# Picking four slots of each layer's first chunk by matmul instead of gathering them

## What was changed

The last four slots of each layer's first chunk are picked as well, as a batch of their own with two pairs, ahead of the second chunk's picks. GpSimd gathers 19 slots there. `amount` and `groups` give the slots and pairs of a batch; the counters that semaphores are compared with take the smaller first batch into account, and the message of the first chunk waits for its picks too.

```diff
     ALL_PICKS = [8, 8, 5, 6]
+    FIRST_PICKS = [4, 4, 4, 4]
...
+    def amount(layer, trip, b):
+        return (FIRST_PICKS if whole(trip, b) else ALL_PICKS)[layer]
+
+    def groups(layer, trip, b):
+        return -(-amount(layer, trip, b) // 2)
...
-                        for s in range(C if whole(trip, b) else C - ALL_PICKS[layer]):
+                        for s in range(C - amount(layer, trip, b)):
                             nc.gpsimd.indirect_dma_start(
...
             def message(layer, trip, b):
...
-                if not whole(trip, b):
-                    v.wait_ge(s_filled, places_before(layer, trip, b) + PLACES[layer])
+                v.wait_ge(s_filled, places_filled(layer, trip, b))
...
             def lead_chunk(layer, trip, b):
-                nxt = following(trip, b)
+                nxt, own, last = following(trip, b), groups(layer, trip, b), is_last(trip, b)
                 if whole(trip, b):
-                    bits(layer, *nxt)
-                    for j in range(4):
-                        select(layer, *nxt, j)
+                    bits(layer, trip, b)
+                    select(layer, trip, b, 0)
+                    select(layer, trip, b, 1)
                     if layer == 1:
                         v.wait_ge(s_rel2, 16)
                         link(weight_parts(rel2, rel2_sb, 0, 2 * BANK))
-                    unfold(layer, *nxt, 0)
-                    unfold(layer, *nxt, 1)
...
+                if not last:
                     bits(layer, *nxt)
                     select(layer, *nxt, 0)
-                if not whole(trip, b):
-                    unfold(layer, trip, b, 2)
...
+                unfold(layer, trip, b, own - 2)
+                if not last:
                     select(layer, *nxt, 1)
...
+                unfold(layer, trip, b, own - 1)
+                if not last:
                     select(layer, *nxt, 2)
+                if whole(trip, b) and layer == 1:
+                    weight_parts(rel2, rel2_sb, 2 * BANK, 2 * BANK).then_inc(s_wparts, 1)
+                elif whole(trip, b):
+                    link(weight_parts(self3, sw_sb, 0, D))
+                    weight_parts(rel3, rel3_sb, 0, R3 * D).then_inc(s_wparts, 1)
                 message(layer, trip, b)
...
             def beside_rel(layer, trip, b):
                 nxt = following(trip, b)
...
+                def run_batch(batch, after):
+                    if after:
+                        replicate_rel(layer, *after)
+                    for q in range(groups(layer, *batch)):
+                        turn_rel(layer, *batch, q)
+                        ahead = (*batch, q + 1) if q + 1 < groups(layer, *batch) else (*after, 0) if after else None
+                        if ahead:
+                            pick_rel(layer, *ahead)
+                        multiply_rel(layer, *batch, q)
+
                 if whole(trip, b):
...
+                    replicate_rel(layer, trip, b)
+                    pick_rel(layer, trip, b, 0)
+                    run_batch((trip, b), nxt)
+                if nxt:
+                    run_batch(nxt, following(*nxt))
```

More of the change, by code:

```diff
@@ L61, in gnn_stack @@
     HOT_PAIRS = 4
-    PLACES = [-(-k // 2) for k in ALL_PICKS]
+    PLACES, FIRST_PLACES = ([-(-k // 2) for k in picks] for picks in (ALL_PICKS, FIRST_PICKS))
     PICKED_CHUNKS = 2 * PAIRS - 1
@@ L90, in rows_in, with is_last, picked_from @@
     def rows_in(layer, trip, b):
-        before = sum((C - k) * PAIRS + (0 if b else k) for k in ALL_PICKS[:layer])
-        some, extra = C - ALL_PICKS[layer], (0 if b else ALL_PICKS[layer])
-        return 16 * (some * trip + (some + extra + before))
+        before = sum((C - k) * PAIRS + (0 if b else k - f)
+                     for k, f in zip(ALL_PICKS[:layer], FIRST_PICKS))
+        some = C - ALL_PICKS[layer]
+        rest = 0 if b else ALL_PICKS[layer] - FIRST_PICKS[layer]
+        return 16 * (some * trip + (some + rest + before))
+    def is_last(trip, b):
+        return isinstance(trip, int) and (trip, b) == (PAIRS - 1, 1)
+    def amount(layer, trip, b):
+        return (FIRST_PICKS if whole(trip, b) else ALL_PICKS)[layer]
+    def groups(layer, trip, b):
+        return -(-amount(layer, trip, b) // 2)
+    def picked_from(layer, trip, b):
+        return trip * (2 * C) + ((b + 1) * C - amount(layer, trip, b))
     assert all(sum(s) == COLS and len(s) == NG and max(s) == G for s in SIZES) and COLS == 25 and PLACES[:2] == [4, 4] and FOLD == 4 and max(ALL_PICKS) <= 8 and ROWS_OF_COLS * P <= 2048
@@ L255, in gnn_stack, with rel_out @@
         rel_turned = psA[:, 3 * BANK:3 * BANK + 2 * P].rearrange("p (s e) -> p s e", s=2)
-        def rel_out(layer, b, i):
-            odd = (b * ALL_PICKS[layer] + i) % 2
+        def rel_out(layer, trip, b, i):
+            odd = ((1 if whole(trip, b) else b) * ALL_PICKS[layer] + i) % 2
             if layer == 2:
@@ L261, in rel_out, with together @@
             return psB[:, (2 + odd) * BANK:(3 + odd) * BANK]
-        def together(layer, q):
-            return min(2, ALL_PICKS[layer] - 2 * q)
+        def together(layer, trip, b, q):
+            return min(2, amount(layer, trip, b) - 2 * q)
         hist = psA[:, 3 * BANK:3 * BANK + 2 * HC]
@@ L401, in following, with counted @@
         def following(trip, b):
-            if isinstance(trip, int) and trip == PAIRS - 1 and b == 1:
+            if is_last(trip, b):
                 return None
             return (trip, 1) if b == 0 else (trip + 1, 0)
+        def counted(first, each, base, layer, trip, b):
+            done = sum(first[l] + each[l] * PICKED_CHUNKS for l in range(base, layer))
+            if whole(trip, b):
+                return done
+            return 2 * each[layer] * trip + (each[layer] * (b - 1) + first[layer] + done)
@@ L425, in gnn_stack, with slots_put, places_freed @@
+        def slots_put(layer, trip, b):
+            return rel_slots(layer, trip, b) + amount(layer, trip, b)
+        def places_freed(before, layer, trip, b, q, base):
+            if whole(trip, b):
+                earlier = PLACES[layer - 1] if layer > base else 0
+            else:
+                earlier = FIRST_PLACES[layer] if isinstance(trip, int) and (trip, b) == (0, 1) else PLACES[layer]
+            return before - earlier + min(q + 1, earlier)
         LEVELS = {2: 4, 3: 3}
         def levels_before(layer, trip, b):
-            k = LEVELS[layer] * ALL_PICKS[layer]
@@ L429, in levels_before @@
-            return 2 * k * trip + (k * (b - 1) + (layer - 2) * LEVELS[2] * ALL_PICKS[2] * PICKED_CHUNKS)
+            leveled = [[LEVELS.get(l, 0) * k for l, k in enumerate(picks)] for picks in (FIRST_PICKS, ALL_PICKS)]
+            return counted(*leveled, 2, layer, trip, b)
         def some(count):
@@ L638, in copy_turned @@
                 def copy_turned(trip, b, q):
-                    n = together(layer, q)
+                    n = together(layer, trip, b, q)
                     act.wait_ge(s_rturn, rel_pairs(layer, trip, b) + q + 1)
@@ L643, in place_rel @@
                 def place_rel(trip, b, q):
-                    for i in range(2 * q, 2 * q + together(layer, q)):
+                    for i in range(2 * q, 2 * q + together(layer, trip, b, q)):
                         act.wait_ge(s_level, levels_before(layer, trip, b) + LEVELS[layer] * (i + 1))
-                        at = (C - ALL_PICKS[layer] + i) * D
-                        nc.scalar.copy(got[b][:, at:at + D], rel_out(layer, b, i)[:, 0:D]).then_inc(s_put, 1)
+                        at = (C - amount(layer, trip, b) + i) * D
+                        nc.scalar.copy(got[b][:, at:at + D], rel_out(layer, trip, b, i)[:, 0:D]).then_inc(s_put, 1)
                 def stage_attr(trip, b):
@@ L655, in place @@
                 def place(trip, b, j):
-                    at = (C - ALL_PICKS[layer] + 2 * j) * D
+                    at = (C - amount(layer, trip, b) + 2 * j) * D
                     act.wait_ge(s_fold, places_before(layer, trip, b) + j + 1)
@@ L671, in rel_chunk @@
                     nxt = following(trip, b)
-                    for q in range(PLACES[layer]):
-                        if nxt:
-                            copy_turned(*nxt, q)
+                    if whole(trip, b):
+                        for q in range(groups(layer, trip, b)):
+                            copy_turned(trip, b, q)
+                            if q:
+                                place_rel(trip, b, q - 1)
+                    for q in range(groups(layer, *nxt) if nxt else 0):
+                        copy_turned(*nxt, q)
                         if q:
[L676 to L679, removed]
+                            place_rel(*nxt, q - 1)
+                        else:
+                            place_rel(trip, b, groups(layer, trip, b) - 1)
                             rel_message(trip, b)
-                    if whole(trip, b):
+                    if not nxt:
```

(122 more changed lines are left out.)

31 lines of the change are left out of this document (14 added, 17 removed).

## What the kernel has to compute

```python
# layer 0: rows of x scaled by out-degree
agg = segment_sum(h[src] * w[:, None], dst)
# layer 1
agg = segment_sum(relu(x[src] + edge_attr), dst)
# layer 2: the source row times the matrix of the edge's relation (32 of them)
out[dst] += x[src] @ rel_weight[edge_type_32]
# layer 3: the same with 16 relations, and a weight for each edge
agg = segment_sum(transformed[src, rel_type] * norm, dst)
# after each layer: x = layernorm(x + layer(x))
```

## The kernel as it stood

| what | value |
|---|---|
| time, median of 3 runs | 3224.08 us (3221.16 to 3225.37) |
| the profiled execution's own time | 3223.03 us |
| its span | 3221.2 us |
| PE (TensorE matmul) busy | 2713.4 us, 84% |
| DVE (VectorE) busy | 2254.0 us, 70% |
| ACT (ScalarE) busy | 743.0 us, 23% |
| POOL (GpSimd) busy | 2235.3 us, 69% |
| gathers of edge rows, L556 | 2,237, mean 954 ns |

### Its profile

How to read it: one execution, slowest core, us unless ns; L and a number is a source line. 1 busy time by engine, 2 the same in 40 slices (tenths; PEclk the granted TensorE clock), 3 DMA queues, 4 the chain that set the end, 5 groups by cost and what they waited for, 6 DMA issues and landing times. The chain is left out here.

```text
span 3221.2 us, 65027 instructions
## 1 busy us (share of the span) xinstructions
PE 2713.4 (84%) x23054; PEld 2109.2 (65%) x23067; DVE 2254.0 (70%) x4379; ACT 743.0 (23%) x1495; POOL 2235.3 (69%) x2347
## 2 busy tenths in 40 slices
PE   7599999995589999996879999999956988889892
PEld 6488888884578878883446665666624666666661
DVE  7777776775566666664467777777755888888885
ACT  1111111111133233223522222222232221222211
POOL 0777777775777777774277777777745777777775
PEclk9999999996799999997989999999978999999996
DMA  3222222222334433434622222222233222222222
GB/s 63 56 64 63 66 70 63 64 63 56 81 101 108 113 101 101 119 103 142 237 55 64 54 64 54 64 63 55 64 121 107 65 61 58 64 64 64 58 60 58
DMA packets 127505, 253.66 MB, mean 79 GB/s; under 512 B 60966, under 2 KB 60966, under 8 KB 124086
## 3 DMA queue, kind: packets, MB, share of 16 engines
q1 hardware_dynamic: 49430, 173.89, 15.1%
q0 software_dynamic: 74784, 76.73, 13.3%
q10 hardware_dynamic: 3229, 2.23, 0.4%
HBM read 107.38 MB, written 144.78 MB: 78 GB/s over the span
## 5 line engine op out<-in xcount | busy, mean ns | idle before, releaser
L556 POOL DMA_INDIRECT got<-table,idx x2237 | 2134.4, 954 | 892.6 <-issue 676.8
L939 PE MATMUL psA<-hist_mem,ytiles 128*128 128x256 bf16 (+1 forms) x7623 | 788.8, 263 | 9.7 <-DVE ytiles L1362 9.7
L939 PEld LDWEIGHTS psA<-hist_mem,ytiles 128*128 128x128 bf16 x7623 | 676.2, 99 | 96.6 <-DVE ytiles L1362 10.0
L846 PE MATMUL psB<-hist_mem,ytiles 128*128 128x256 bf16 (+1 forms) x5544 | 558.2, 263 | 76.1 <-ACT got L658 75.6
L846 PE MATMUL psB<-parts,ytiles 128*128 128x256 bf16 (+1 forms) x5544 | 556.2, 262 | 44.5 <-ACT got L658 31.0
L846 PEld LDWEIGHTS psB<-hist_mem,ytiles 128*128 128x128 bf16 x5544 | 486.9, 98 | 140.5 <-issue 60.1
L846 PEld LDWEIGHTS psB<-parts,ytiles 128*128 128x128 bf16 x5544 | 485.7, 98 | 108.0 <-issue 36.3
L1297 DVE TENSOR_TENSOR_SCAN msgT<-psB,msgT 128x368 f32<-128x368 f32 x544 | 471.1, 909 | 4.7
L1369 DVE COPY_PREDICATED psB<-rel_bits,psB 128x64 f32<-128x64 int32 (+3 forms) x922 | 320.3, 350 | 95.5 <-DVE psB L1369 17.1
L959 PE MATMUL psB<-attr_mem,picked_T 128*128 128x512 f32 x724 | 345.9, 600 | 16.9 <-ACT got L647 15.5
L719 ACT COPY run<-msgT 128x1472 f32<-128x1472 f32 x136 | 193.1, 1420 | 211.3 <-DVE msgT L1297 211.3
(11 more groups left out here) (206 smaller groups left out, 2258.3 us busy)
## 6 DMA issues: line engine op xcount, KB each, us to landing
running_sums<-run SPq DMA_DIRECT2D x136, 736.0 KB
got<-table,idx POOLq DMA_INDIRECT x2237
table<-ytiles SPq DMA_DIRECT2D x25, 1024.0 KB, 4.2
attr_mem<-in_edge_attr_dram SPq DMA_DIRECT2D x68, 368.0 KB
table<-ytiles SPq DMA_DIRECT2D x25, 512.0 KB, 2.7
ends_sum<-running_sums,end_i POOLq DMA_INDIRECT x100, 2.5
edge_w<-in_edge_weight_dram SPq DMA_DIRECT2D x4, 195.5 KB, 4.4
rows<-in_edge_type_dram SPq DMA_DIRECT2D x4, 195.5 KB, 6.5
```

The source lines that it names most:

```text
L556: nc.gpsimd.indirect_dma_start(out=got[b][:, s * D:(s + 1) * D], out_offset=None, in_=tables[layer], in_offset=bass.IndirectOffsetOnAxis(a ...
L846: last = nc.tensor.matmul(folded(j)[:, i, 0:w, :], hot_pair(j)[:, i, c, :], table_parts[layer][:, FOLD * c:FOLD * c + w, k * D:(k + 1) * D ...
L939: last = nc.tensor.matmul(rel_fold[:, s, 0:w, :], hot_pair(q)[:, s, c, :], table_parts[layer][:, FOLD * c:FOLD * c + w, k * D:(k + 1) * D] ...
```

## Measured

New time over old: 0.9939, so faster.

| | before | after |
|---|---|---|
| time, median | 3224.57 us (4 runs, 3221.16 to 3225.37) | 3204.31 us (4 runs, 3202.92 to 3205.20) |
| ratio, 95% interval | | 0.9939 (0.9922 to 0.9956) |
| span of the profiled execution | 3221.2 us | 3203.2 us |
| PE busy | 2713.4 us | 2749.3 us |
| DVE busy | 2254.0 us | 2279.5 us |

What follows compares the result with a forecast made beforehand. The prediction took GpSimd's gathers to set the pace inside every layer: 3224.1 - 20.0 = 3204.1 us, with about one microsecond given back 3205 us, between 3201 and 3213 us; faster by over 0.2% had 0.87.

Steps and rivals of the forecast that it cites:

- 16 gathers fewer on the engine that sets the pace: Inside every layer on GpSimd: four gathers fewer in each of four layers take 16 x 1.25 = 20.0 us off the path.
- The added picks cost nothing that can be seen: Two added pair picks a layer on TensorE, VectorE and ScalarE, 4.1 us a pair, run beside the gathers and cost nothing.
- Layer 0 as the tightest layer: Layer 0's start: first message near 130 us, third chunk's gathers at 137.7; some 5 us remain and nothing stalls.
- In the later layers the first batch would be done while the remaining 19 gathers still run: Layers after layer 0, first chunk: the first batch of picks is done within the remaining 19 gathers, about 24 us.
- The pick side catches up before each layer's end: Each layer's end: picks catch up before the last chunk, as their idle time suggests, so two added pairs cost nothing.
- The rival: Layer ends: the pick chain ends each layer, adding 4 x 8.2 = 33 us, about 3257 us; slower by over 0.2% given 0.04.
- One microsecond given back at starts and ends: At the layer starts and ends: about one microsecond of the gain is lost, making 3204.1 us into 3205 us.

## Looking back

### Why the prediction was right

The forecast was 3205 us, between 3201 and 3213; the kernel takes 3204.31 us.

**The main cause: 16 gathers fewer on the engine that sets the pace.** The forecast took 16 x 1.25 = 20.0 us off. The four layers' gather stretches became 20.0 us shorter (2814.85 to 2794.83 us), and the median fell by 20.3 us; in a second set of runs it fell by 17.4 us. With the new picks kept and the 16 gathers put back into a tile nobody reads, the kernel took 3223.61 us, 0.9996 of the kernel before (0.9987 to 1.0006). So the gain is the gathers, and within the 4 us that this interval leaves no part of it comes from the picks or from the new order of work.

**The added picks cost nothing that can be seen.** Right. With the same 16 gathers left out and no picks in their place the kernel took 3207.48 us, 0.9945 of the kernel before, against 0.9939 with the picks; GpSimd was idle for 676.0 us inside the layers without the picks and for 675.5 us with them. The extra 34 us of TensorE's work and 26 us of VectorE's inside the layers ran wholly beside the gathers.

**Layer 0 as the tightest layer, with 5 us of room before GpSimd fills the first chunk's buffer again.** Right in kind, a little pessimistic in size. The first message started at 128.54 us where about 130 was forecast, the third chunk at 138.35 where 137.7 was, so the room from staged indices to the third chunk was 7.9 us. The forecast had the added pairs ahead of this message; in fact the first batch's two pairs took the place of two pairs of the second chunk, which moved behind it, so the work ahead of it hardly grew. This room was the smallest of the four (14.2, 14.0 and 17.3 us in layers 1 to 3). A VectorE pause of 19.3 us at each layer's start overran it, gave GpSimd its longest wait for staged indices, 13.3 us in layer 0, and took the kernel to 3232.1 us, 25.4 us more than the changed kernel on the same chip; a pause of 6.4 us cost 0.9 us there.

**In the later layers the first batch would be done while the remaining 19 gathers still run.** This held in layer 1 (the picked rows were in place at 827.69 us, the last of the 19 gathers was issued by 835.75 us) and missed in layers 2 and 3. In layer 2 the last picked row was in place at 1605.26 us, when the last of the 19 gathers had been issued by 1598.24 us; in layer 3 at 2450.31 against 2448.14 us. The first message of these layers was held by the picks, not by the gathers, by about 5 us in layer 2 (an estimate from when layer 1's rows landed) and by 0.3 us in layer 3. The forecast did not fail with this step, because what the picks must meet is the reuse of the first chunk's buffer, one whole chunk later (1621.04 us in layer 2, with the indices staged at 1607.01 us). The forecast had worked that deadline out for layer 0 only, and called layer 0 the tightest without showing it; as far as this step goes, that the late picks of layers 2 and 3 had room was luck.

**The pick side catches up before each layer's end.** Right. Once a layer's gathers are done, GpSimd gathers the running sums at which the destinations end. From the end of the last gather of rows to the first of these, its timeline has 15.4, 14.4, 12.1 and 13.5 us before, and 15.5, 14.3, 12.0 and 14.0 us after. The rival, in which the pick chain ends each layer and the kernel takes 3257 us, would have made them grow by up to 8 us each. The catching up can be read off layer 2: the room from staged indices to the gather that needs them was 14.0 us after the first chunk, grew from chunk to chunk, and was back at the 19.4 us of the kernel before after the fifteenth of 34. With the pause of 19.3 us it had come back only to 11.0 us by the end, and GpSimd's gap after layer 2's last gather grew by 3.7 us.

**One microsecond given back at starts and ends.** The medians show none (20.3 us of 20.0). In the two profiled executions the time outside the gather stretches grew by 2.0 us, from 406.4 to 408.4 us. It was 408.7 us with the gathers left out and no picks, and 408.5 us with the picks kept and the gathers put back, so no run shows the picks as its cause; only one execution of the kernel before was profiled.

### What to carry to other kernels

When one engine issues without a gap but its own for a whole stage, the stage is its instruction count times its spacing, and work moved from it to engines that still finish in time is gained in full. Here TensorE took it although it was busy for 84% of the span before and 86% after. Before moving it, look for the true deadline of the moved work: here it was not the landing of the other rows but the next use of the double buffer, a chunk later, so that even a batch that was complete 7 us after the last gather had been issued cost nothing. That room can be read off the trace as the distance from the release of the buffer to the issue that needs it, and an artificial pause longer than the room shows whether the reading holds.

### What the runs showed of the hardware

A gather's issue takes longer beside some VectorE work. In the kernel with 42 added VectorE operations (two fp32 inputs, both in SBUF, output in SBUF) each gather in layer 3 took 1.07 us while they ran (the first 1.15 us), until 2468.5 us, and 0.94 us after; GpSimd's timeline:

```profile
2466.38 1.08 POOL L583 DMA_INDIRECT got<-table,idx  x1 [0.30 <-issue]
2467.77 1.07 POOL L583 DMA_INDIRECT got<-table,idx  x1 [0.30 <-issue]
2469.14 0.94 POOL L583 DMA_INDIRECT got<-table,idx  x1 [0.30 <-issue]
2470.39 0.95 POOL L583 DMA_INDIRECT got<-table,idx  x1 [0.30 <-issue]
```

In layer 3, where 14 gathers ran beside the pause, that is 14 x 0.13 = 1.8 us, and GpSimd's busy time in that stretch grew by 1.9 us. A gather takes its row numbers from SBUF (the tile `idx`). The Trainium skill says in "SBUF — State Buffer", section "Who interferes with whom", that a VectorE instruction with two SBUF inputs contends with a GpSimd instruction that reads SBUF. The trace agrees that the two get in each other's way, with 0.13 us a gather; no run here isolates at which access.

The changed kernel has longer ones still in layer 0, and so has the kernel before (1.65 us at 126.54 us). In the changed kernel, gathers that started at 125.23 and 127.22 us took 1.68 and 1.65 us, while VectorE split the weights (casts from fp32 to bf16 at 124.12 and 126.11 us, and two-input subtractions between and after). Which of these operations holds the gather was not isolated.
